# Query and key parts through DRAM in seven transfers, two maxima terms, and denominators straight to their rows

### Which function is being tuned?

```python
def _mha(q_in, k_in, v_in, ...):                     # block 2; block 1 does the same per half
    q, k, v = (in @ w + b) split into 16 heads of 16
    scores = jnp.einsum('bhqd,bhkd->bhqk', q, k) / jnp.sqrt(hd)
    if mask is not None:
        scores = jnp.where(mask == 0, -1e9, scores)
    attn = jax.nn.softmax(scores, axis=-1)
    out = jnp.einsum('bhqk,bhkd->bhqd', attn, v)
    return out.reshape(b, sq, d) @ ow + ob

# block 1
x0 = x0 + g * mha(mod(ln(x0)));  x1 = x1 + g * mha(mod(ln(x1)))
x  = x + g * cross attention of each half to the other
x  = x + g * mlp_gelu(mod(ln(x)))
# block 2
x = layernorm(x + _mha(x, x, x, mask))
x = layernorm(x + _mha(x, ctx, ctx, None))
x = layernorm(x + relu(x @ w1 + b1) @ w2 + b2)
```

### What does the change do?

The split now writes all six term tiles with one transfer into one of four scratch buffers in DRAM, and six transfers read the rows of QS or KS from there. S3 has its terms in another order (and the lower-order terms of the keys are stored reversed) so that two or three terms lie together in DRAM. The steps of a split on the engines are cut in two (`split`, `split_end`), and the write and the reads come 2, 3 and 3 steps after one another, where all twelve transfers came 6 steps after the split before. Where a split is marked quick, all follow at once, in both kernels. The negative maximum has two bf16 terms instead of three, and two transfers lay them in QS instead of six, so QS and KS have 51 rows in the first matmul instead of 52. The denominators go from Oe straight to the rows of dd, without a DRAM buffer between; the reciprocals' write to DRAM and the read back of them (`norm_in`) are issued two steps apart.

```diff
-KROWS = (52, 48)
+KROWS = (51, 48)
...
-SPLIT = 6
+SPLIT = (2, 3, 3)
...
-        S3 = sb("S3", [P, 3, 2, CH], BF16)
+        S3 = sb("S3", [P, 2, 3, CH], BF16)
...
-        scr_d = dram("scr_d", [2, H, CH], F32)
+        scr = [dram(f"scr{i}", [2 * 3 * P * CH], BF16) for i in range(4)]
         scr_r = dram("scr_r", [2, H, CH], F32)
...
             def split():
                 flush_later()
                 it = item("split")
-                it.cols, it.quick = cols, quick
+                it.q, it.cols, it.quick = q, cols, quick
                 it.f_act, it.f_dve = n["qf_act"], n["qf_dve"]
-                it.s3_free = mark.get("s3_free")
+                it.s3_free = n["scr_out"]
                 it.hi, it.rest, it.mid, it.low = up("hi_done"), up("rest_done"), up("mid_done"), up("lo_done")
                 mark["qf_free" if quick else "xn_free"] = ("lo_done", it.low)
-                later.append([0 if quick else SPLIT, lambda: to_rows(it.low)])
+                ends.append(lambda: split_end(it))
+                if quick:
+                    flush_ends()
+                later.extend([[SPLIT[0], flush_ends], [SPLIT[1], lambda: to_dram(it)], [SPLIT[2], lambda: to_rows(it)]])
                 if quick:
                     flush_later()
 
-            def to_rows(low):
+            def split_end(of):
+                it = item("split_end")
+                it.q, it.cols, it.quick = q, cols, quick
+                it.rest, it.mid, it.low = of.rest, of.mid, of.low
+            def to_dram(of):
+                it = item("split_out")
+                it.cols, it.low = cols, of.low
+                of.k = it.k = n["scr_use"] % 4
+                n["scr_use"] += 1
+                it.scr_free = mark.get(("scr_free", it.k))
+                dma(it, "scr_out", 1)
+                of.out = it.landed
+            def to_rows(of):
                 it = item("split_in")
-                it.q, it.cols, it.lo, it.slot, it.low = q, cols, lo, slot, low
+                it.q, it.cols, it.lo, it.slot, it.k, it.out = q, cols, lo, slot, of.k, of.out
                 it.over = [mark[k] for k in [("qs_free", slot)] if k in mark] if q else over
-                dma(it, name, 12)
-                mark["s3_free"] = (name, it.landed)
+                dma(it, name, 6)
+                mark["scr_free", it.k] = (name, it.landed)
                 if not q:
                     mark["k", name] = (name, it.landed)
...
-                it.split = up("nm_split", 4)
+                it.nm2_free = mark.get(("nm2_free", u.b), 0)
+                it.split = up("nm_split", 2)
...
-                dma(it, "m_in", 6)
+                dma(it, "m_in", 2)
...
-            def na():
-                it = item("norm_a")
-                it.ob, it.on, it.free = ob, mark["on"], n[f"r_out{ob}"]
-                dma(it, f"dd_in{ob}", 1)
-                hold["dd"] = it.landed
             def nb():
                 it = item("norm_b")
-                it.ob, it.dd, it.rec = ob, hold["dd"], up("rec_done")
-                it.free, it.od_free = n[f"r_in{ob}"], mark.get("od_free", 0)
-                it.out_was, it.out = n[f"r_out{ob}"], up(f"r_out{ob}", 16)
+                it.ob, it.dd, it.rec = ob, mark["on"], up("rec_done")
+                dma(it, f"r_out{ob}", 1)
+                hold["out"] = it.landed
+            def ni():
+                it = item("norm_in")
+                it.ob, it.out, it.od_free = ob, hold["out"], mark.get("od_free", 0)
                 dma(it, f"r_in{ob}", 2)
                 hold["r"] = it.landed
...
-            norms.extend([(0, na), (DL[0], nb), (DL[1], nc_), (DL[2], lambda: None)])
+            norms.extend([(DL[0], nb), (2, ni), (DL[1] - 2, nc_), (DL[2], lambda: None)])
...
+        def flush_ends():
+            while ends:
+                ends.pop(0)()
...
-            while later and later[0][0] <= 0:
-                later.pop(0)[1]()
-            for f in later:
-                f[0] -= 1
+            if later:
+                later[0][0] -= 1
+                if later[0][0] <= 0:
+                    later.pop(0)[1]()
...
-                if it.kind == "split_in":
+                if it.kind == "split_out":
                     q.wait_ge(S["lo_done"], it.low)
+                    if it.scr_free is not None:
+                        q.wait_ge(S[it.scr_free[0]], it.scr_free[1])
+                    q.wait_ge(S["scr_out"], it.was)
+                    load(eng, scr[it.k][0:6 * P * it.cols].rearrange("(t p n) -> p t n", t=6, p=P),
+                         S3[:, :, :, 0:it.cols].rearrange("p a t n -> p (a t) n"), "scr_out")
+                elif it.kind == "split_in":
+                    q.wait_ge(S["scr_out"], it.out)
                     q.wait_ge(S[it.sem], it.was)
                     for name, v in it.over:
                         q.wait_ge(S[name], v)
-                    for r, t in enumerate(QTERM if it.q else KTERM):
-                        for j in range(2):
-                            lo = 64 * j + 16 * (r % 3)
-                            src = S3[:, t, j, 0:it.cols]
+                    own = scr[it.k][0:6 * P * it.cols].rearrange("(a t d p n) -> a t d p n", a=2, t=3, d=HD, n=it.cols)
+                    for j in range(2):
+                        for part, lo, t, k in ((0, 0, 0 if it.q else 2, 1), (0, 16, 0 if it.q else 1, 2), (1, 0, 0, 3)):
+                            lo += 64 * j
+                            src = own[j, t:t + k].rearrange("t d p n -> (t d) p n")
                             if it.q:
-                                load(eng, QS[lo:lo + 16, r // 3, it.slot, :, :], src, it.sem)
+                                load(eng, QS[lo:lo + 16 * k, part, it.slot, :, :], src, it.sem)
                             else:
-                                load(eng, KS[lo:lo + 16, r // 3, :, it.lo:it.lo + it.cols], src, it.sem)
+                                load(eng, KS[lo:lo + 16 * k, part, :, it.lo:it.lo + it.cols], src, it.sem)
                 elif it.kind == "fin_b":
                     u = it.u
                     q.wait_ge(S["mr_done"], it.mr)
...
                     q.wait_ge(S["m_ready"], it.last)
                     if it.qs_free is not None:
                         q.wait_ge(S[it.qs_free[0]], it.qs_free[1])
-                    for t in range(3):
-                        for j in range(2):
-                            r = 64 * j + 49 + t
-                            load(eng, QS[r:r + 1, 0, u.qs, 2 * u.hg:2 * u.hg + 2, :].rearrange("a p (k c) -> a (p k) c", c=P),
-                                 mr[16 * t + 8 * j:16 * t + 8 * j + 8, u.b, :], "m_in")
+                    for t in range(2):
+                        load(eng, QS[49 + t:50 + t + 64:64, 0, u.qs, 2 * u.hg:2 * u.hg + 2, :], mr[16 * t:16 * t + 16, u.b, :],
+                             "m_in")
                 elif it.kind == "evict":
                     u = it.u
                     hg, ob = u.hg, u.c % 2
...
                     q.wait_ge(S["o_out"], it.was)
                     q.wait_ge(S["ot_done"], it.on_free)
                     q.wait_ge(S["mod_done"], it.bb_free)
-                    q.wait_ge(S[f"dd_in{ob}"], it.d_free)
+                    q.wait_ge(S[f"r_out{ob}"], it.d_free)
                     for j in range(4):
                         lo = 64 * (hg % 2) + 16 * j
                         load(eng, ON[lo:lo + 16, hg // 2, :], Oe[32 * j:32 * j + 16, 0, :], "o_out")
-                    load(eng, scr_d[ob, 4 * hg:4 * hg + 4, :], Oe[16:128:32, 0, :], "o_out")
-                elif it.kind == "norm_a":
-                    q.wait_ge(S["o_out"], it.on)
-                    q.wait_ge(S[f"r_out{it.ob}"], it.free)
-                    q.wait_ge(S[it.sem], it.was)
-                    load(eng, dd[:, it.ob, :], scr_d[it.ob].rearrange("h (s c) -> (h s) c", c=64), it.sem)
+                    load(eng, dd[32 * hg:32 * hg + 32, ob, :], Oe[16:128:32, 0, :], "o_out")
                 elif it.kind == "norm_b":
                     ob = it.ob
                     q.wait_ge(S["rec_done"], it.rec)
-                    q.wait_ge(S[f"r_in{ob}"], it.free)
-                    q.wait_ge(S[f"r_out{ob}"], it.out_was)
-                    load(eng, scr_r[ob].rearrange("h (s c) -> (h s) c", c=64), dd[:, ob, :], f"r_out{ob}")
+                    q.wait_ge(S[f"r_out{ob}"], it.was)
+                    load(eng, scr_r[ob].rearrange("h (s c) -> (h s) c", c=64), dd[:, ob, :], it.sem)
+                elif it.kind == "norm_in":
+                    ob = it.ob
                     q.wait_ge(S[f"r_out{ob}"], it.out)
                     q.wait_ge(S["m_ready"], it.od_free)
+                    q.wait_ge(S[it.sem], it.was)
                     for k in range(2):
                         load(eng, OD[:, k, :], bass.AP(scr_r.tensor, scr_r[ob, 8 * k, 0:1].offset,
                                                        [[CH, 8], [0, 16], [1, CH]]), it.sem)
...
```

(76 more changed lines are left out.)

7 lines of the change are left out of this document (3 added, 4 removed), and 4 rows, old and new, of the table S.

### Where does the old version spend its time?

How to read it: one execution, slowest core, us unless ns; L and a number is a source line. 1 busy time by engine, 2 the same in 40 slices (tenths; PEclk the granted TensorE clock), 3 DMA queues, 4 the chain that set the end, 5 groups by cost and what they waited for, 6 DMA issues and landing times.

```text
span 2468.4 us, 34352 instructions
## 1 busy us (share of the span) xinstructions
PE 2071.6 (84%) x12890; PEld 806.1 (33%) x12890; DVE 1571.2 (64%) x2867; ACT 1259.7 (51%) x2386; POOL 500.6 (20%) x592
## 2 busy tenths in 40 slices
PE   3689979888797989878995868899879999999975
PEld 2322213222122343432432432132224333434414
DVE  3378869767675748545553536687566897697703
ACT  1026647455443646534772535268524686485560
POOL 0013232424123121211203232020211202101100
PEclk8769989889779999998997989599869999999987
DMA  6605222441126120233205331102020202000000
GB/s 124 86 35 91 69 46 69 75 85 51 22 55 78 32 29 24 42 48 54 37 13 85 49 75 34 20 20 32 25 28 28 29 6 45 12 4 15 12 15 10
DMA packets 103245, 105.45 MB, mean 43 GB/s; under 512 B 30957, under 2 KB 90718, under 8 KB 101022
## 3 DMA queue, kind: packets, MB, share of 16 engines
q1 hardware_dynamic: 103070, 103.17, 23.2%
HBM read 46.23 MB, written 3.15 MB: 20 GB/s over the span
## 4 chain that ended last, share of the span: by engine, by line
PE 59%; DVE 12%; SPq 8%; DMA 7%; ACT 6%; issue 4%; POOL 4%; POOLq 0%; ACTq 0%; DVEq 0%
PE ps L1287 16%; PE ps L1241 14%; PE ps L1262 11%; SPq L1058 8%; DVE mx L1525 7%; PE ps L1393 5%; PE ps L1382 4%; PE ps L1346 3%; ACT PT L1455 3%; PE ps L1370 2%; DMA QS<-S 2%; PE ps L1335 1%; DVE st L1548 1%; PE ps L1358 1%; POOL S L1791 1%
## 5 line engine op out<-in xcount | busy, mean ns | idle before, releaser
L1455 ACT ACTIVATE PT<-ps 128x512 f32<-128x512 f32 (+1 forms) x2112 | 1097.6, 603 | 775.0 <-PE ps L1241 770.1
L1525 DVE TENSOR_REDUCE mx<-ps 128x1 f32<-128x512 f32 x2048 | 1280.7, 683 | 287.3 <-PE ps L1262 284.9
L1262 PE MATMUL ps<-KS,QS 49*128 49x512 bf16 x2048 | 553.6, 413 | 178.9 <-DVE mx L1525 105.7
L1241 PE MATMUL ps<-QS,KS 52*128 52x512 bf16 (+3 forms) x4224 | 629.6, 395 | 16.3 <-DMA QS<-mr 15.7
L1287 PE MATMUL ps<-PT,Vt 128*32 128x512 f32 (+1 forms) x4224 | 594.8, 636 | 0.0
L1262 PEld LDWEIGHTS ps<-KS,QS 49*128 49x128 bf16 x2048 | 149.7, 96 | 790.5 <-DVE mx L1525 546.5
L1241 PEld LDWEIGHTS ps<-QS,KS 52*128 52x128 bf16 (+3 forms) x4224 | 212.9, 97 | 283.7 <-ACT PT L1455 83.3
L1761 POOL CAST nm<-nm 128x16 bf16<-128x16 f32 x64 | 12.6, 197 | 732.4 <-DVE nm L1538 732.4
L1287 PEld LDWEIGHTS ps<-PT,Vt 128*32 128x32 f32 (+1 forms) x4224 | 85.1, 110 | 155.2 <-issue 151.0
L1382 PE MATMUL ps<-XT,big 128*128 128x256 f32 x512 | 122.7, 393 | 4.6 <-ACT XT L1469 1.3
L1346 PE MATMUL ps<-XT,wA 128*128 128x512 f32 (+1 forms) x216 | 113.4, 656 | 11.6 <-DMA wA<-in_L_xattn_ca_qw 5.3
(11 more groups left out here) (108 smaller groups left out, 1156.9 us busy)
## 6 DMA issues: line engine op xcount, KB each, us to landing
QS<-S SPq DMA_DIRECT2D x192, 128.0 KB, 6.2
KS<-S SPq DMA_DIRECT2D x144, 128.0 KB, 5.9
big<-in_mask_1x1xSxS_ik SPq DMA_DIRECT2D x16, 1024.0 KB, 5.0
ON<-Oe SPq DMA_DIRECT2D x256, 32.0 KB
OD<-scr_r SPq DMA_DIRECT2D x32, 256.0 KB
QS<-mr SPq DMA_DIRECT2D x384, 2.0 KB
x<-in_x SPq DMA_DIRECT2D x8, 512.0 KB, 4.7
big<-in_L_xattn_mlp_fc_w SPq DMA_DIRECT2D x2, 1024.0 KB, 10.0
```

The source lines that it names most:

```text
L1241: z = eng.matmul(ps[0:w, it.bank[j], :], KS[lo:hi, part, pr, col:col + w], QS[lo:hi, part, u.qs, pr, :], start=part == 0, stop=part == 1 a ...
L1262: return eng.matmul(mbank(it)[:, 0:w], QS[lo:lo + MR, 0, u.qs, pr, 128 * it.tq:128 * it.tq + 128], KS[lo:lo + MR, 0, pr, it.lo:it.hi], sta ...
L1455: eng.activation(PT[0:w, it.pt * 4 + 2 * it.pp + j, :], ps[0:w, it.bank[j], :], ACT.Exp, scale=0.25).then_inc(S["exp_done"], 1)
L1525: eng.tensor_reduce(out=mx[:, u.b, c, it.i:it.i + 1], in_=mbank(it)[:, 0:it.hi - it.lo], axis=AX.X, op=ALU.max).then_inc(S["max_done"], 1)
```

### What were the times without the change?

| | before |
|---|---|
| time, median of 3 runs | 2462.68 us (2461.64 to 2462.72) |
| profiled execution, its own time | 2470.19 us |
| its span in the trace | 2468.4 us |
| TensorE matmul (PE) busy | 2071.6 us (84%) |
| VectorE (DVE) busy | 1571.2 us (64%) |
| ScalarE (ACT) busy | 1259.7 us (51%) |
| GpSimd (POOL) busy | 500.6 us (20%) |
| chain that ended last, by engine | PE 59%, DVE 12%, SPq 8%, DMA 7%, ACT 6%, issue 4%, POOL 4% |
| packets moved | 103245, 105.45 MB |

### What happened to the run time?

Run time went down by 3.0%.

The changed kernel takes 2391.18 us (median of 4 runs, 2383.91 to 2404.26), against 2462.7 us for the kernel before on the same chip, so the medians lie 71.5 us apart. The ratio of the times, estimated over all runs, is 0.9696 with a 95% interval of 0.9665 to 0.9728. The profiled execution has a span of 2391.5 us, 76.9 us shorter than the one before.

What follows compares the result with a forecast made beforehand. TensorE, busy 84% of the span, was taken to bound the kernel. Gains of about 10, 20 and 15 us, 2 us at the tail and some 6 us sum to 53 us: 2410 us, 2375 to 2448 us in 8 of 10 cases.

Steps and rivals of the forecast that it cites:

- splits: Bursts of splits in the in-order queue: about 10 us gained in the first 100 us, about 20 us later on.
- maxima rows: In the transfer queue: about 15 us gained from maxima rows that no longer queue behind twelve issues.
- denominators: At the kernel's tail: 2 us gained because a DRAM hop of the denominators falls away.
- a share of 6 us: In the queue: some 6 us gained from norms and evictions that queue behind less.
- The step: Queue time saved, 160 us for maxima rows and 85 us for splits, is nearly all off the path.
- one every 15 us instead of 22: In bursts of splits: 15 us from one to the next instead of about 22, 7 us less per further split.
- the reason given: In bursts of splits: S3 is free once one write has landed, after 15 us.
- The way to the other side: Queue blocked while each write lands, rows 3 us later in 28 splits: about 2485 us; slower by over 0.2% with 0.87's counterpart 0.09.

### Why was the prediction right, and where its terms were not?

**The outcome.** The forecast was 2410 us within 2375 to 2448 us, faster, by 53 us in the sum. The kernel takes 2391.18 us, 71.5 us less. The direction and the place were right: TensorE executes as many matmuls as before, and the gain came where the single in-order queue of transfers was the end of the chain. The terms were not. The splits were forecast at 30 us and brought 17 us when they alone were changed; maxima rows (15 us) brought 22 us and denominators (2 us, and a share of 6 us) 23 us. That the sum came near is in part luck, since these misses offset each other.

**The main cause** is that one in-order queue, SyncE's, issues all transfers, and what stands in it holds up what comes behind. For splits and maxima rows the thing that counts is the number of issues, 1220 in 751 us before and 801 in 447 us after. The queue's share of the chain that ended last fell from 192 to 69 us. With the two maxima rows laid by six transfers instead of two and the rest of the change in place, the kernel took 2417.3 us, 26 us more, at the same bytes. With twelve reads from DRAM instead of six, in a kernel that had only the split changed, the time rose by 26 us, from 2456.6 to 2482.4 us, and TensorE's waits for the split's own rows by 20.9 us. The denominators are another case: the direct way alone left the queue's issuing at 751 us and still gained 23 us, by a hop less that had to queue. The Trainium skill, Perfetto Trace Analysis, section What "DMA-bound" means, names an issuing engine's sequencer full of DMA slices as one of the ways in which a kernel is bound by transfers, and says that this window is the making of descriptors and not the moving of data. The traces agree that bytes weren't the limit: the change moves 126.7 MB instead of 105.5 MB and is faster all the same. Here the queue isn't full over the span (751 of 2468 us), only in bursts, and those stand on the chain.

**Maxima rows, forecast at 15 us.** The step said that nearly all of the queue time saved, 160 us for these rows and 85 us for splits, is off the path, since TensorE waited only 15.7 us for maxima rows. The page before already said otherwise: issuing was 8% of the chain, 192 us. Alone, two transfers instead of six made the kernel 22 us faster (ratio 0.9909), and putting six back into the whole cost 26 us. The term was mis-sized because TensorE's direct wait counts only the rows' own lateness, not that of the splits and evictions that queue behind them. With six put back it rose by only 5.5 us, from 7.5 to 13.0 us.

**Splits, forecast at 30 us, 10 of them at the start.** The start, up to the first unit's eviction, gained 12.7 us, 10.6 us with the split's change alone, about as forecast, though the other two parts without it gained 7.4 us there as well. In a burst of three splits the forecast was one every 15 us instead of 22. The second came after 13.0 us, the third after 21.6 us, since both now waited for VectorE's projection: 9.2 us gained in the burst instead of 14. The write of 768 KB landed in 3.6 us (median), where 8 us were assumed from the old rows' landings. The step that failed is the reason given, that S3, the tile that holds the terms of a split, comes free after one write. It is real, for GpSimd no longer waits for S3 (74.9 us before), but it doesn't carry the gain by itself: with twelve reads from DRAM instead of six S3 comes free by the same write, and the kernel was 0.5% slower than the one before. It pays only with the shorter row of issues. Alone the split's change was worth 17 us (ratio 0.9931). In the whole it was worth 37 us: with the split put back the kernel took 2427.8 us. A sum of parts, each measured alone, doesn't show that; it fell 0.5% short of the whole.

**Denominators, forecast at 2 us at the tail, and a share of 6 us.** This was the step that failed by most. The direct way alone made the kernel 23 us faster (ratio 0.9908), and as much (0.9897) when the order of the background work was held as before. The stretch behind the last eviction, where the 2 us were expected, went from 78.6 to 76.9 us in the whole. But the chain before the change had the two hops of the denominators in the middle of the span too: one landed 7.57 us after 1144.93 us, issued behind twelve transfers of a split, and VectorE waited there in front of its maxima reductions. Those waits, the longest aside, fell from 24.7 us to 3.2 us with the order held, to 6.2 us without that, and to 1.8 us in the whole. That they are the gain is the likely reading and not shown alone, since the queue's own 22.1 us of waiting for the first hop went away in the same edit.

**A term that the sum didn't have** is TensorE's clock. The matmuls were busy for 17.2 us less at a mean granted clock of 0.907 instead of 0.901. This came along with the shorter idle time, and no run separates the two.

**The way to the other side, 2485 us.** The fear was that the queue stands blocked while each write lands, and that rows arrive later. The queue does wait, 72.5 us in 18 waits. With the reads right behind the write it waited 110.8 us, and the ratio was 0.9706, not to be told from 0.9696. The stages a few steps apart are therefore not shown to matter, and at most some 12 us could hang on them. What later rows cost shows in the run with twelve reads, at 2482.4 us, where no saving in issues stands against it.

What stays open is which other part the split needs for its surplus, how much of the denominators' gain is VectorE's wait and how much the queue's, and how much of the whole is the clock.

### What carries over to other kernels?

When one in-order queue issues all transfers, count its issues at 0.3 to 0.6 us each in the bursts, not over the span, and look for what stands behind them: a wait of TensorE or VectorE names only the transfer that came last. A hop over DRAM whose second half has to queue behind another stage's row of transfers can cost that whole row, and a longer landing besides (7.57 us instead of 1.7 us here), so a direct write can be worth more than its own landing. And measure such parts together as well as alone, since the split here was worth 17 us alone and 37 us with the other two. Last, when idle time of TensorE goes away, compare the granted clock and its busy time as well: here 17 of 77 us stood there.

### What did the runs show of the hardware that was not expected?

- One write of 768 KB from 128 partitions took 0.371 us to issue and 3.6 us to land, less than the 6.2 us of one transfer of 128 KB in the rows of twelve that it replaced.
- The time of an issue depends on the form of the transfer. The reads of queries, whose runs in DRAM and in QS are 8 KB long, took 0.421 us; the same reads of keys, with runs of 1 KB in KS, took 0.602 us; a maxima row took 0.629 us from 8 partitions and 0.546 us from 16.
- With 20% more bytes the transfers' own time was no greater: 23.2% of the 16 engines' span before (103.17 MB) and 22.8% after (124.42 MB), in 103070 and 97134 packets.
